# An attention and expert layer on one core: another spread of the start-up work, and another place for the split of q and k

## The edit

The prologue first. ScalarE clears `v_blocks`, sets its columns of ones, and clears or fills three stack halves; VectorE makes the normalised x of batches 0 to 2 in one pass. Only the modulation columns are made at the start; the rows (matmuls, gates, their store to `mod_dram`) come behind turn -2, in the banks `st0` and `st1`. Turn -1 makes x, q, k and v of batch 2 ahead of its heads, not between them. In every turn POOL's order is changed: it was split of q and k of batch b+3, x of batch b+4, maxima of heads 0 to 7 of batch b+1; it is x, maxima, split. SyncE's order within a turn is as before, but for the store of the rows in turn -1.

```diff
@@ sync
-            sp.wait_ge(mod_rows_steps, 7)
-            sp.dma_start(mod_dram, mod_rows[:]).then_inc(mod_rows_stored, 16)
...
             def step(b, f, u):
+                if f == -1:
+                    sp.wait_ge(mod_rows_steps, 7)
+                    sp.dma_start(mod_dram, mod_rows[:]).then_inc(mod_rows_stored, 16)
@@ gpsimd, step
-                if 0 <= f + 3 < BATCH:
-                    b3 = b + 3
-                    need(pool, qk_ok, b3 + 1)
-
-                    if f > -3:
-                        pool.wait_ge(stack_in[(u + 2) % BUFS], stacked(b + 2, (u + 2) % BUFS))
-                        settle(pool, p_settled)
-                        split_qk(pool, b3)
                 if 0 <= f + 4 < BATCH + (f == 1):
...
-                    pool.tensor_tensor(xhat[:], x_keep[:, bass.ds(TPB * b4, TPB), :], mv[:, :, 0:1].to_broadcast([P, TPB, EMB]), ALU.subtract).then_inc(xsub_ok, 1)
-                    pool.wait_ge(xsub_ok, b4 + 1)
-                    pool.tensor_tensor(xhat[:], xhat[:], rstd[:].rearrange("p (t o) -> p t o", o=1).to_broadcast([P, TPB, EMB]), ALU.mult).then_inc(xhat_ok, 1)
-                if f == -4:
-                    pool.memset(q_stack[:, 1].bitcast(F32), 0.0).then_inc(stack_init[1], 1)
-                    pool.memset(v_blocks[:], 0.0).then_inc(v_blocks_clear, 1)
-                    pool.wait_ge(v_blocks_clear, 1)
-                    for buf in range(BUFS):
...
-                    pool.memset(q_stack[:, 2].bitcast(F32), 0.0).then_inc(stack_init[2], 1)
-                if f == -3:
+                    if f > -2:
+                        pool.tensor_tensor(xhat[:], x_keep[:, bass.ds(TPB * b4, TPB), :], mv[:, :, 0:1].to_broadcast([P, TPB, EMB]), ALU.subtract).then_inc(xsub_ok, 1)
+                        pool.wait_ge(xsub_ok, b4 - 2)
+                        pool.tensor_tensor(xhat[:], xhat[:], rstd[:].rearrange("p (t o) -> p t o", o=1).to_broadcast([P, TPB, EMB]), ALU.mult).then_inc(xhat_ok, 1)
+                if 0 <= f + 1 < BATCH:
+                    split_max(b + 1, (u + 1) % BUFS, 0)
+                if 0 <= f + 3 < BATCH:
+                    b3 = b + 3
+                    need(pool, qk_ok, b3 + 1)
+
+                    if f > -3:
+                        pool.wait_ge(stack_in[(u + 2) % BUFS], stacked(b + 2, (u + 2) % BUFS))
+                        settle(pool, p_settled)
+                        split_qk(pool, b3)
+                if f == -2:
                     pool.memset(k_stack[:, 3].bitcast(F32), 1.0).then_inc(stack_init[3], 1)
                     pool.memset(q_stack[:, 3].bitcast(F32), 0.0).then_inc(stack_init[3], 1)
...
-                if 0 <= f + 1 < BATCH:
-                    split_max(b + 1, (u + 1) % BUFS, 0)
@@ scalar
-            act.wait_ge(gen_in, 16)
-            act.activation(gen_abs[:], gen[:], ACT.Abs).then_inc(gen_abs_ok, 1)
+            act.wait_ge(const_ok, 2)
+            def fill(dst, value):
...
+                return act.activation(dst, ones[:, 0:1].to_broadcast([P, n]), ACT.Identity, scale=value)
+
+            fill(v_blocks[:].rearrange("p a t h w -> p (a t h w)"), 0.0).then_inc(v_blocks_clear, 1)
+            act.wait_ge(v_blocks_clear, 1)
+            for i in range(2):
+                col = OW * i + HDIM
+                last = fill(v_blocks[:].rearrange("p a t (m i) w -> p (a t m) i w", i=2)[:, :, i, col], 1.0)
+            last.then_inc(v_blocks_clear, 1)
             act.wait_ge(c_turned, 1)
...
+            fill_stack(q_stack, 1, 0.0)
...
-                    if n == SLOT["x_modulate"] and pre:
+                    if n == (0 if f == -1 else SLOT["x_modulate"]) and pre:
...
+                    if f == -3 and n == HEADS - 1:
+                        act.wait_ge(gen_in, 16)
+                        act.activation(gen_abs[:], gen[:], ACT.Abs).then_inc(gen_abs_ok, 1)
+                        fill_stack(k_stack, 2, 1.0)
+                        fill_stack(q_stack, 2, 0.0)
@@ tensor
-            pe.matmul(mx[0:BATCH, 128:128 + 3 * EMB], c_t[:], wmod[:, 3 * EMB:6 * EMB], start=True, stop=True)
-            pe.matmul(my[0:BATCH, 0:EMB], c_t[:], wmod[:, 2 * EMB:3 * EMB], start=True, stop=True)
-            pe.matmul(my[0:BATCH, EMB:2 * EMB], bv_col.to_broadcast([P, BATCH]), wo, start=True, stop=True)
...
+            def modulation_rows():
+                pe.matmul(st_bank[0][0:BATCH, 0:3 * EMB], c_t[:], wmod[:, 3 * EMB:6 * EMB], start=True, stop=True)
+                pe.matmul(st_bank[1][0:BATCH, 0:EMB], c_t[:], wmod[:, 2 * EMB:3 * EMB], start=True, stop=True)
+                pe.matmul(st_bank[1][0:BATCH, EMB:2 * EMB], bv_col.to_broadcast([P, BATCH]), wo, start=True, stop=True).then_inc(mod_pe, 1)
...
+                if f == -1:
+                    x_turn_of_batch()
+                    qk_of_batch()
+                    v_of_batch()
                 for n in range(HEADS):
...
             def between():
 
+                modulation_rows()
@@ vector
-            def modulations():
+            def modulation_cols():
...
                         last.then_inc(stat_ok, 1)
-                        if f == -4:
-                            dve.memset(k_stack[:, 1].bitcast(F32), 1.0).then_inc(stack_init[1], 1)
+                        if f < -1:
+                            dve.wait_ge(rstd_ok, b4 + 1)
+                            need(dve, x_turned, b4)
+                            for t in range(TPB):
+                                last = dve.tensor_scalar(xhat[:, t, :], tile(TPB * b4 + t), mv[:, t, 0:1], rstd[:, t:t + 1], ALU.subtract, ALU.mult)
+                            last.then_inc(xhat_ok, 1)
...
-                        dve.memset(k_stack[:, 2].bitcast(F32), 1.0).then_inc(stack_init[2], 1)
+                        dve.memset(k_stack[:, 1].bitcast(F32), 1.0).then_inc(stack_init[1], 1)
...
                 if f == -4:
+                    modulation_cols()
+                if f == -2:
                     modulations()
```

More of the change, by code:

```diff
@@ L583, in _ @@
             act.activation(c_exp[:], c_row[:], ACT.Exp, scale=-1.0).then_inc(c_exp_ok, 1)
-            act.wait_ge(gen_in, 16)
-            act.activation(gen_abs[:], gen[:], ACT.Abs).then_inc(gen_abs_ok, 1)
+            act.wait_ge(const_ok, 2)
+            def fill(dst, value):
+                n = 1
+                for size in dst.shape[1:]:
+                    n = n * size
+                return act.activation(dst, ones[:, 0:1].to_broadcast([P, n]), ACT.Identity, scale=value)
[5 more added lines that the diff above has]
+            last.then_inc(v_blocks_clear, 1)
             act.wait_ge(c_turned, 1)
@@ L589, in _, with fill_stack @@
             act.activation(c_t[:], mx[:, 0:BATCH], ACT.Identity).then_inc(c_t_ok, 1)
+            def fill_stack(stack, u, value):
+                fill(stack[:, u].rearrange("p m t -> p (m t)"), value).then_inc(stack_init[u], 1)
+            fill_stack(q_stack, 1, 0.0)
             def o_evac(b, r):
@@ L635, in step @@
                         max_evac(b, 1, my)
-                    if n == SLOT["qk_bias"] and pre:
+                    if n == (0 if f == -1 else SLOT["qk_bias"]) and pre:
                         act.wait_ge(qk_done, b3 + 1)
@@ L641, in step @@
                         last.then_inc(qk_ok, 1)
-                    if n == SLOT["v_evac"] and pre:
+                    if n == (0 if f == -1 else SLOT["v_evac"]) and pre:
                         act.wait_ge(v_done, b3 + 1)
@@ L853, in scores_t, with x_turn_of_batch, qk_of_batch, v_of_batch @@
                                      tile_position=(row, 0))
+                def x_turn_of_batch():
+                    pe.wait_ge(xhat_ok, b3 + 1)
+                    if f == -3:
+                        pe.wait_ge(mod_ok, 1)
+                    need(pe, qk_ok, b3)
+                    if f == 1:
+                        pe.wait_ge(residual_ok, b)
+                    for t in range(TPB):
+                        last = pe.transpose(mx[:, P * t:P * (t + 1)], xhat[:, t, :], ident[:])
+                    last.then_inc(x_turned, 1)
+                def qk_of_batch():
+                    pe.wait_ge(h_ok, b3 + 1)
+                    for i, w in enumerate(w_qk[ul % 2]):
+                        last = pe.matmul(mx[:, SEQ * i:SEQ * (i + 1)], w, h_t[:], start=True, stop=True)
+                    last.then_inc(qk_done, 1)
+                def v_of_batch():
+                    if live:
+                        pe.wait_ge(max_row_ok, 2 * b + 2)
+                    else:
+                        need(pe, v_ok, b3)
+                    for t in range(TPB):
+                        last = pe.matmul(my[:, EMB * t:EMB * (t + 1)], h_t[:, P * t:P * (t + 1)], wv, start=True, stop=True)
+                    last.then_inc(v_done, 1)
+                if f == -1:
+                    x_turn_of_batch()
+                    qk_of_batch()
+                    v_of_batch()
                 for n in range(HEADS):
@@ L872, in step @@
                                 last.then_inc(scores_t_done, 1)
```

(14 more changed lines are left out.)

## The program it belongs to

```python
mod = (_silu(L0_c) @ L0_wmod).reshape(L0_c.shape[0], 6, 1, -1)
sa, ca, ga, sb, cb, gb = (mod[:, 0], mod[:, 1], mod[:, 2], mod[:, 3], mod[:, 4], mod[:, 5])
ga = (2 * (ga >= 0) - 1) * jnp.maximum(jnp.abs(ga), 0.25)
gb = (2 * (gb >= 0) - 1) * jnp.maximum(jnp.abs(gb), 0.25)
h = _layernorm(x, axis=-1) * (1 + ca) + sa
x = x + ga * attention(h)        # q, k, v = h @ w + b; softmax(q k / sqrt(8)) v; @ wo + bo
h = _layernorm(x, axis=-1) * (1 + cb) + sb
x = x + gb * ffn(h)              # layernorm, MLP, top-2 of 6 experts, expm rotations, gate, residual
```

## Where the time went without the edit

| | |
|---|---|
| times of three runs | 611.99, 612.11, 619.57 us (median 612.11) |
| the profiled execution | 612.95 us, span 611.2 us |
| busy PE, DVE, ACT, POOL | 88%, 71%, 52%, 35% of the span |
| mean granted clock of TensorE | 0.959 of full speed |
| the chain that ended last | PE 57%, DVE 22%, issue 7%, ACT 7% |
| a stack transfer (128 KB), issue to landing | 2.4 us, 128 of them |
| a gate row transfer from `mod_dram`, issue to landing | 2.9 us |

### Its profile

How to read it: one execution, slowest core, us unless ns; L and a number is a source line. 1 busy time by engine, 2 the same in 40 slices (tenths; PEclk the granted TensorE clock), 3 DMA queues, 4 the chain that set the end, 5 groups by cost and what they waited for, 6 DMA issues and landing times.

```text
span 611.2 us, 13733 instructions
## 1 busy us (share of the span) xinstructions
PE 538.1 (88%) x4259; PEld 399.0 (65%) x4259; DVE 436.2 (71%) x1211; ACT 316.5 (52%) x639; POOL 211.4 (35%) x332
## 2 busy tenths in 40 slices
PE   2689989889888998888986999999999999999994
PEld 1367655555555555555554668888888888888893
DVE  6558766777766677767686646797879797877865
ACT  1214565666656666656564464554545554546441
POOL 7741533223332133321313002343525161716131
PEclk9969988999989999989898699999999999999998
DMA  8541222022320222211400010010101010100000
GB/s 239 195 112 37 72 80 71 22 72 81 79 78 19 62 79 79 70 37 53 104 12 11 2 55 1 1 43 1 45 1 43 0 43 0 43 0 26 1 18 18
DMA packets 33654, 30.66 MB, mean 50 GB/s; under 512 B 3223, under 2 KB 32452, under 8 KB 33492
## 3 DMA queue, kind: packets, MB, share of 16 engines
q1 hardware_dynamic: 33620, 30.23, 17.4%
HBM read 10.78 MB, written 2.14 MB: 21 GB/s over the span
## 4 chain that ended last, share of the span: by engine, by line
PE 57%; DVE 22%; issue 7%; ACT 7%; POOL 2%; DMA 1%; SPq 1%; ACTq 1%; DVEq 0%; POOLq 0%
PE smax L845 14%; PE pv L755 11%; PE st L1009 5%; PE smax L1034 4%; PE pv L794 3%; DVE v_blocks L1349 3%; DVE gen_t L1371 2%; PE mx L894 2%; DVE st L1183 2%; PE pv L805 2%; DVE gen_abs L1371 2%; PE st L851 2%; PE mx L777 2%; PE pv L788 2%; ACT qk L640 2%
## 5 line engine op out<-in xcount | busy, mean ns | idle before, releaser
L1274 DVE TENSOR_REDUCE row_max<-smax 128x2 f32<-128x512 f32 x256 | 173.0, 687 | 81.8 <-PE smax L845 77.6
L625 ACT ACTIVATE prob<-st 128x512 f32<-128x512 f32 x256 | 148.8, 598 | 120.4 <-PE st L851 119.4
L698 ACT ACTIVATE prob<-smax,vec_cols 128x512 f32<-128x512 f32 x128 | 86.2, 683 | 101.4 <-PE smax L1034 101.3
L845 PE MATMUL smax<-stacks 60*128 60x256 f32 x512 | 124.2, 336 | 9.2 <-DVE row_max L1274 8.4
L851 PE MATMUL st<-stacks 62*128 62x256 f32 x512 | 123.4, 334 | 0.3 <-ACT prob L625 0.2
L1034 PE MATMUL smax<-stacks 128*128 128x512 f32 x384 | 119.7, 420 | 0.0
L845 PEld LDWEIGHTS smax<-stacks 60*128 60x128 f32 x512 | 77.9, 197 | 62.2 <-DVE row_max L1274 29.0
L1009 PEld LDWEIGHTS st<-ew_rot,prob 128*128 128x128 f32 x768 | 99.3, 191 | 20.8 <-ACT prob L698 8.9
L1009 PE MATMUL st<-ew_rot,prob 128*128 128x128 f32 x768 | 102.4, 276 | 7.8 <-ACT prob L698 7.8
L851 PEld LDWEIGHTS st<-stacks 62*128 62x128 f32 x512 | 76.9, 194 | 2.5 <-ACT prob L625 1.3
L755 PE MATMUL pv<-prob,v_blocks 128*32 128x256 f32 x1024 | 75.4, 416 | 0.0
(11 more groups left out here) (213 smaller groups left out, 755.5 us busy)
## 6 DMA issues: line engine op xcount, KB each, us to landing
stacks<-qk_parts SPq DMA_DIRECT2D x128, 128.0 KB, 2.4
w_ffn<-in_w_ffn SPq DMA_DIRECT2D x1, 2051.0 KB, 16.3
gate_b<-mod_dram SPq DMA_DIRECT2D x16, 128.0 KB, 2.9
mod_b<-mod_dram SPq DMA_DIRECT2D x16, 128.0 KB, 3.0
out<-prob SPq DMA_DIRECT2D x8, 256.0 KB, 2.4
stacks<-max_rows SPq DMA_DIRECT2D x64, 8.0 KB
mod_b<-mod_dram SPq DMA_DIRECT2D x16, 64.0 KB, 3.1
w_attn<-in_w_attn SPq DMA_DIRECT2D x1, 768.0 KB, 6.3
```

The costliest lines, as they stand in the source:

```text
L625: act.activation(prob[:, n % 8, :], st_bank[n % 2][:], ACT.Exp, scale=SCALE).then_inc(exp_done, 1)
L698: act.activation(hid[:, c % 4, :], smax_bank[c % 2][:], ACT.Gelu, bias=b1c[:, c:c + 1]).then_inc(gelu_ok, 1)
L845: return pe.matmul(smax_bank[n % 2][:, SEQ * t:SEQ * (t + 1)], q_stack[row:row + TERMS, un, m, P * t:P * (t + 1)], k_stack[row:row + TERMS ...
L1274: dve.tensor_reduce(row_max[:, (u + 1) % 2, place(n, u + 1)[2], :], smax_bank[n % 2][:].rearrange("p (t k) -> p t k", t=TPB), AX_X, ALU.ma ...
```

## On the chip

Slower: a run takes 3.7% more time than it did.

The changed kernel takes 634.9 us (median of 10 runs), the kernel before 612.0 us in the runs beside it: a ratio of 1.037, 95% interval 1.033 to 1.042. It is slower, as forecast, but by 22.9 us and not by 14, and 634.9 us lies above the range of 611 to 633. Some executions of each kernel were slow ones with a lower granted clock: the medians here are of all of them, the ratios and their intervals of the fast ones alone.

The account below looks back on a forecast made before the run. The kernel before was taken to be bound by TensorE and, in the batch loop, by a ring through the next batch's row maxima. 612 us plus 16 for the loop less 2 for the prologue gave 626 us, range 611 to 633.

Parts of the forecast that it names:

- the maxima would land too late: Batch loop: later split delays SyncE's stores of the next batch's maxima, landing at 170.5; a turn of 18.7 us takes about 20.2.
- The rival: Batch loop: maxima stores still land in the slack, leaving only the prologue's gain, 609 us; no chance of its own given.
- slow-clock turns hide part of it: Batch loop: slow-clock turns and the long first hide part of the delay, so 1.3 us for 12 turns, 16 us.
- The prologue, 1 to 4 us gained: Before the first full turn: fewer matmuls ahead of the modulation columns, q, k of batch 0 earlier; 2 us taken off.

## Review

### Why the direction was right and the size was not

The main cause of the 22.9 us is a queue on SyncE, worth about 21 us of them. Each turn of the batch loop needs the row maxima of the next batch in its stacks before it can open. SyncE issues them behind the eight transfers of another batch's stack, which take it 5.1 us. The change lets POOL split q and k, which those eight wait for, only after it has split the maxima of head 7; so the eight begin 12.1 us after a turn's opening and no longer 7.4, the maxima are ready at 13.8 us but issued at 17.3, and TensorE stands for about 1.6 us at the start of thirteen turns. Shown by this: POOL's late split alone, put into the kernel before, made it 640.1 us; with the early split put back into the changed kernel, it took 610.8 us; with the late split kept and SyncE's two kinds of issues swapped, the changed kernel took 612.6 us.

Point by point:

- **That the maxima would land too late, and by how much in a turn at full clock: right.** The forecast was a landing that lets the next turn open 20.2 us after the last, not 18.7. It was 20.2, against 18.55 to 18.66.
- **The rival, that the stores of the maxima would still land in the slack (609 us): did not come true.** Head 7 was no earlier to speak of (POOL took up its maxima 9.6 us after the opening, 9.9 before), and from the start of the second store to TensorE's next matmul passed 1.9 us.
- **That slow-clock turns hide part of it, so 1.3 us for each of 12 turns, 16 us: wrong.** This is the step that failed. A turn with one stretch at the lower clock level (1.2 GHz and not 2.4) went from 20.07 to 21.66 us, the same 1.6 us. In those turns the scores up to head 7 were stretched too, so the split, and with it the stores, came later as well: POOL took up the maxima of head 7 11.1 us after the opening in such a turn, 9.6 in one at full clock. The wait was simply added. Read in windows of 0.57 us, all eight stretches in the twelve turns of the changed kernel lay ahead of that point, so no row shows what one behind it would have cost. The count was one short besides: the stack of the last batch is issued in turn 12, so turn 13 opens late too (1.7 us). Thirteen times 1.6 us is 21 us, where the forecast had 16.
- **Not in the sum: single issues of 1.3 to 1.9 us.** Three of them in the profiled loop added 2.9 us. Before, one of 1.65 us left its turn at 18.55 us, as SyncE had slack; with SyncE on the path, the turn with one of 1.93 us took 21.48 us and not 20.2.
- **The prologue, 1 to 4 us gained, 2 in the sum: not to be told in the time.** In the pair of profiled executions turn 0 opened 2.9 us sooner. But with the early split put back, which leaves just the new prologue, the ratio to the kernel before is 1.002 (0.998 to 1.006), so the runs show none of the 2 us. The opening of turn 0 varies more than that, and with the clock granted ahead of it: three kernels with this prologue opened it at 48.4, 50.2 and 53.4 us with a mean granted clock of 0.72, 0.66 and 0.50 from 30 us on, the kernel before at 53.1 us with 0.78. (In the first of them POOL split ahead of the maxima, in the last SyncE stored the maxima first.) So at a like clock the prologue is the shorter one, as forecast; why that doesn't reach the time is not shown. A fourth kernel, with half of the stack transfers, opened turn 0 at 54.8 us at 0.66: there a small VectorE operation stood 4.85 us beside POOL's memsets and not 0.17, and TensorE waited for what came of it.

In the pair of profiled executions 19.2 us (12 times 1.6; turn 0 alone lost only 1.1), 2.9 us of long issues and some 4.5 us for eight stretches at the lower clock instead of five come to 26.6 of the 27.1 us that the twelve turns lost. The three further stretches aren't shown to be the change's doing: with the late order alone in the old kernel there were five of them again, at the same loss per turn. What makes them come was not tried. The profiled execution of the changed kernel (640.0 us) lay 5 us above the median of 634.9, and its mean granted clock of 0.944 near the low end of its runs (0.940 to 0.967), which fits those three stretches but doesn't prove it.

### What to carry to other kernels

When one queue carries two kinds of transfers in a fixed order, anything that delays the condition of the first delays the second, though nothing links them in the data: before moving a producer, add up the issue time between its release and the urgent transfer, and issue the urgent one first. Work that looks too early may have to keep its place when something urgent stands behind it in a queue. And once a wait is on the path, don't discount it for stretches in which other engines run slower, unless a row shows that they slow only what comes after it.

The Trainium skill, "Perfetto Trace Analysis", section "Optimizing DMA Performance", says that solid DMA slices on an issuing engine's sequencer are descriptor generation and not data movement. In this trace the eight slices fill 5.10 us of SyncE and ready maxima wait 3.5 us behind them; what SyncE does in a slice no row shows. The Trainium skill, "DMA: Bandwidth & Descriptors", section "Anatomy of one DMA — SWDGE (gpsimd) path", puts the fixed time of a transfer that GpSimd issues at about 2.0 us, most of it until the write is confirmed. The maxima are issued by SyncE; for them the trace has nearly the same, 1.9 us from the start of the second store (244.79) to TensorE's next matmul (246.67).

### What the runs showed beyond that

- An issue on SyncE of one 128 KB stack transfer takes 0.60 us, but two or three of the 104 in turns 0 to 12 took 1.3 to 1.9 us: 1.51, 1.93 and 1.30 us in the changed kernel, 1.54, 1.47 and 1.47 us with the late split alone, 1.84 and 1.65 us before. All of these lie in the first 160 us, and none came later in those loops. Why they are long is open.
- Two small VectorE operations beside POOL's memsets ended within 0.1 us of a memset's end: one on 16 elements a partition took 2.68 us in the prologue before, up to 15.23 us (the memset ended at 15.20), one on 4 elements 4.85 us with half of the transfers, up to 32.47 us (the last of a row of memsets at 32.44).
- The granted clock fell in some turns and not in others that did the same work with the same busy time of the other engines: before, 20.07 us with TensorE busy for 18.13 at a mean clock of 0.91, beside 18.55 us with 16.61 at 1.00.
- The kernel before ranged from 604.9 to 618.0 us over 19 runs. One profile of each of two kernels can differ by more than 3 us from this alone.
